# Decoder layer on one core: the transposes of the probabilities put in front of the query product in each attention unit

## The chip, the cores and the metric

One of the eight cores of a Trainium2 chip runs the whole program. The metric is the device time of one execution in microseconds (us). The time before is the median of three runs; the profile is one execution more.

## The reference

One decoder layer over 64 sequences of 64 tokens with 128 features, all in float32, in three parts, each added to its input and normalised:

```
x = layernorm(x + selective_scan_block(x))
x = layernorm(x + cross_attention(ctx, x))      # the change is here
x = layernorm(x + mixture_of_experts(x))        # 32 experts, 4 per token, and a shared one

def cross_attention(x, latents):                # 16 heads of 64
    x, lat = layer_norm(x, g_m, b_m), layer_norm(latents, g_l, b_l)
    q = lat @ Wq
    k, v = split(concatenate([x, lat]) @ Wkv)
    attn = softmax(q k^T / 8)
    return (attn v) @ Wout
```

## The kernel before, in words

Each engine has its own program, written out by hand: five functions that issue instructions in a fixed order and wait on semaphores that the others increment. A first phase does the scan block (to about 170 us), a second one the rest: the attention stage (to about 675 us), the routing of tokens to experts, the experts, and the final sums.

The attention stage works in 16 steps `k` of 4 sequences, with 8 units `u` in a step: one sequence and half of the heads each. The key and value weights are folded into the query and output weights, so that the tokens themselves (`kvT`, 128 features by 128 tokens, and `kvtok`, the same the other way round) serve as keys and values. For every engine the loop body `step` goes through slots `s` = 0 to 7, and what it does in a slot belongs to several units at once, so that the engines overlap. In slot `s` TensorE does, in this order:

- the scores of unit `s + 2` (L1082, tile `PA`): four products of 128 by 128, for `qT` and `kvT`;
- the product of the turned probabilities `pT` of unit `s` with the values `kvtok` (L1090, tile `PZ`);
- in slots 2, 3 and 5 two or four small products for the routing and the output of the step before;
- one piece of the query product (L941 in `query`, tile `PB`, first half): six products of 128 by 256 of the normalised latents with the folded weights, in three parts each (high by high, high by low, low by high). Piece `i` is done in slot `i + 1` for the next step, piece 7 in slot 0 of its own step. Piece 0, in slot 1, is the first to read the next step's `lat_hi` and `lat_lo` and waits for `s_ll` (L1107);
- the turn of the probabilities of unit `s + 1` (L1116, tile `PB`, second half): four transposes of `pnorm`, behind waits for `s_pn` (L1113) and `s_ptc` (L1114);
- in slot 0 the transposes of the next step's tokens (L1126), from which ScalarE makes `lat_hi` and `kvT` and VectorE `lat_lo`;
- the output projection of two heads (L1054 in `project`, tile `PU`), six products of 128 by 256.

What comes between the scores and the turn of a unit lies on three other engines. VectorE takes the negative maximum `nmx` (L1703) in the slot of the scores; ScalarE does four exponentials with their row sums (L1303); VectorE takes the reciprocal `rec` (L1742); GpSimd multiplies, `pnorm` (L1465), or from step 11 on VectorE does it itself (L1746). After the turn VectorE copies the result out, `pT` (L1722). VectorE's order in a slot is: in slot 1 first `lat_lo` (L1691); then `nmx` of unit `s + 2`, the low part of the output of unit `s - 1` (L1709), `pT` of unit `s + 1`, `rec` of unit `s + 2`, with pieces of the normalisation and of the routing before and behind `rec`. ScalarE's order is: the exponentials, the copy of the query piece `qT` (L945), the high part of the output (L1317), and in slot 0 `lat_hi` (L1321) and `kvT` (L1322). In steps 9 to 11 the first half of the tokens is ranked by expert on the way: TensorE multiplies the `mask` (L1043, L1046) into the bank of the token transposes, and VectorE copies the results out as `cnt` (L1569) and `place` (L1642).

Of the kernel before, what the change touches and what calls it, by code (L numbers as in the profile page):

```python
# [16 lines left out]
P = 128  # L17
# [27 lines left out]
def at_least(eng, sem, n):  # L45

    if not (isinstance(n, int) and n <= 0):
        eng.wait_ge(sem, n)
# [610 lines left out]
def back_phase(nc, ctx, t, w, ctx_in, xall, xs_rows, y_rows, out, bank, sems, rest, base):  # L659
# [39 lines left out]
    pr, pn = ([a.at(f"{n}{j}", [P, 4, P], two + 4096 * i + 2048 * j) for j in range(2)] for i, n in enumerate(("probs", "pnorm")))  # L699
# [71 lines left out]
    psT, psQ = (PB[:, j * MT:j * MT + MT] for j in range(2))  # L771
# [35 lines left out]
    def active(k):  # L807

        if not isinstance(k, int):
            return (True,) * 4  # L810
        return tuple(0 <= k + d < AS for d in (2, 1, 0, -1))

    def routed(k):

        return not isinstance(k, int) or k >= 2

    def unit(k, par, u):

        _, front, core, tail = active(k)
        if u >= UNITS:  # L820
            return k * UNITS + u, 1 - par, u - UNITS, front
        if u < 0:
            return k * UNITS + u, 1 - par, u + UNITS, tail
        return k * UNITS + u, par, u, core

    def piece(k, par, s):

        _, front, core, _ = active(k)
        return (k * UNITS + s + 7, 1 - par, s - 1, front) if s >= 1 else (k * UNITS + 7, par, 7, core)
# [106 lines left out]
    def query(pe, dst, p2, i):  # L936
        lh, ll = (rows2(m[p2][:, :]) for m in (lath, latl))
        for j in range(2):
            mh, ml = t["m_hi"][:, 2 * i + j, :], t["m_lo"][:, 2 * i + j, :]
            for m, (l, r) in enumerate(((mh, lh), (mh, ll), (ml, lh))):  # L940
                last = pe.matmul(dst[:, j * AT:j * AT + AT], l, r, start=(m == 0), stop=(m == 2))  # L941
        last.then_inc(s_qp, 1)
# [78 lines left out]
    def tensor(pe):  # L1021
        def route_x(k, front):
            if front is not None:
                pe.wait_ge(s_ll, k + 2 if front else AS)
                pe.wait_ge(s_kvT, k + 2 if front else AS)
            pe.wait_ge(s_x2s, 2 * (k - 1))
            for i in range(2):
                last = pe.transpose(psX[:, i * P:i * P + P], x2s[:, i, :], t["ident"][:, :])
            last.then_inc(s_rt, 1)

        def route_l(k):
            pe.wait_ge(s_rh, k - 1)
            for i in range(2):
                last = pe.matmul(psX[:, 256 + i * E:256 + (i + 1) * E], x2T[:, i * P:i * P + P], t["rT"][:, :], start=True, stop=True)
            last.then_inc(s_rlg, 1)
# [4 lines left out]
        def rank_all(g, bank):  # L1040
            pe.wait_ge(s_const, 4)
            pe.wait_ge(s_mk, RT // 2 * (g + 1))
            pe.matmul(bank[:, :], ones[:, :], chosen(g), start=True, stop=True).then_inc(s_rk, 1)  # L1043
# [4 lines left out]
        def project(hd):  # L1048

            for j in range(2):  # L1050
                nh, nl = t["n_hi"][:, hd + j, :], t["n_lo"][:, hd + j, :]
                o_hi, o_lo = (o[:, hd + j, :, :].rearrange("p b q -> p (b q)") for o in (oh, ol))
                for m, (l, r) in enumerate(((nh, o_hi), (nh, o_lo), (nl, o_hi))):
                    last = pe.matmul(psN[:, 0:AT], l, r, start=(hd + j == 0 and m == 0), stop=(hd + j == HEADS - 1 and m == 2))  # L1054
            last.then_inc(s_Np, 1)

        def finish(bank):

            for i in range(2):
                last = pe.transpose(bank[:, i * P:i * P + P], res[:, i * P:i * P + P], t["ident"][:, :])  # L1060
            last.then_inc(s_fp, 1)

        def step(k, par, first=0):
            prep, front, core, tail = active(k)
            for s in range(first, UNITS):

                if first and s == first:
                    pe.wait_ge(s_q, lead["pieces"])
                    pe.wait_ge(sems["dBu"], MS)
                if isinstance(k, int) and (k, s) == (0, 0):  # L1070
                    pe.wait_ge(sems["xcz"], MS)
                if isinstance(k, int) and (k, s) == (0, 4):
                    pe.wait_ge(sems["h"], MS)
                n, p2, u, there = unit(k, par, s + 2)
                if there:
                    b, g = u % AB, u // AB
                    pe.wait_ge(s_q, (n - u) + 4 * g + 4)
                    if u == 0:
                        pe.wait_ge(s_kvT, k + 2)
                    at_least(pe, s_P, n * 4 - 4)  # L1080
                    for c in range(4):
                        last = pe.matmul(psS[u % 2][:, c * P:c * P + P], qT[g][:, b, 2 * c:2 * c + 2, :].rearrange("p h q -> p (h q)"),  # L1082
                                         kvT[p2][:, b * P:b * P + P], start=True, stop=True)
                    last.then_inc(s_S, 1)

                n, p2, u, there = unit(k, par, s)
                if there:
                    pe.wait_ge(s_ptc, n + 1)
                    at_least(pe, s_ol, n - 1)
                    pe.matmul(psO[u % 2][:, :], kvtok[p2][:, u % AB, :], pt[u % 2][:, :], start=True, stop=True).then_inc(s_O, 1)  # L1090
                if s == 2 and routed(k):
                    route_x(k, front)
                if s == 3 and routed(k):
                    route_l(k)
                if s == 5 and tail:
                    pe.wait_ge(s_res, k)
                    if routed(k):
                        pe.wait_ge(s_L, k - 1)
                    else:
                        pe.wait_ge(s_ll, k + 2)  # L1100
                        pe.wait_ge(s_kvT, k + 2)
                    finish(psX)

                n, p2, i, there = piece(k, par, s)
                if there:
                    if i == 0:
                        pe.wait_ge(s_ll, k + 2)  # L1107
                    at_least(pe, s_q, n)
                    query(pe, psQ, p2, i)

                n, p2, u, there = unit(k, par, s + 1)
                if there:
                    pe.wait_ge(s_pn, n + 1)  # L1113
                    at_least(pe, s_ptc, n)  # L1114
                    for c in range(4):
                        last = pe.transpose(psT[:, c * P:c * P + P], pn[u % 2][:, c, :], t["ident"][:, :])  # L1116
                    last.then_inc(s_T, 1)
                if s == 0 and front:
                    pe.wait_ge(s_kvtok, k + 2)
                    at_least(pe, s_h, k - 1)  # L1120
                    if isinstance(k, int) and k == 10:
                        pe.wait_ge(s_lr, 1)
                    if isinstance(k, int) and k == 13:
                        pe.wait_ge(s_ee, 1)
                    for b in range(AB):
                        last = pe.transpose(psX[:, b * P:b * P + P], kvtok[1 - par][:, b, :], t["ident"][:, :])  # L1126
                    last.then_inc(s_kvp, 1)

                if core if s >= 4 else tail:
                    if s == 4:  # L1130
                        pe.wait_ge(s_ol, k * UNITS + 4)
                        at_least(pe, s_res, k)
                    if s == 0:
                        pe.wait_ge(s_ol, k * UNITS)
                    project((2 * s + 8) % HEADS)
                if isinstance(k, int) and k == 9:
                    if s == 6:
                        pe.wait_ge(s_h, k)
                        rank_all(0, psX)
                    if s == 7:  # L1140
                        pe.wait_ge(s_cnt, 1)
                        rank_low(0)
                if isinstance(k, int) and (k, s) == (12, 6):
                    pe.wait_ge(s_h, k)
                    pe.wait_ge(s_ei, 3)
                    pe.matmul(psX[0:1, 0:P], eidq[:, 0:1], t["ident"][:, :], start=True, stop=True).then_inc(s_ep, 1)
                if isinstance(k, int) and (k, s) == (-1, 6):
                    rest["state_rows"](pe, MS - 1)
                if isinstance(k, int) and (k, s) == (0, 0):
                    rest["output_rows"](pe, MS)  # L1150
# [905 lines left out]
```

## Time and profile before

| | us |
|---|---|
| median of the runs | 962.7 |
| lowest and highest run | 960.82, 965.58 |
| the profiled execution | 964.89 |
| its span, from the first to the last instruction | 962.7 |
| TensorE busy | 884.3 |
| VectorE busy | 712.8 |
| ScalarE busy | 609.5 |
| GpSimd busy | 459.9 |

In the rows PE is TensorE's products, PEld its weight loads, DVE VectorE, ACT ScalarE, POOL GpSimd and SP the queue that issues most transfers. A row of the timeline has the start and the duration in us, the engine, the line, the operation, the tile written and the tiles read, and their shapes; x8 stands for eight instructions in one row. In brackets stands how long the engine was idle before it and what it waited for. TensorE's products overlap, so the next row may start before the one above has ended.

### The profile page before, as it was taken

What the parts mean: (1) busy time and instruction counts of PE and PEld (TensorE: products, weight loads), DVE (VectorE), ACT (ScalarE), POOL (GpSimd) and SP (SyncE); (2) the same over time, 40 slices, a digit from 0 to 9 for tenths busy, and PEclk for the clock granted to TensorE, in tenths of its full rate; (3) what the DMA queues carried; (4) which work ended last, traced back from release to release, by engine and by line L of the source; (5) the groups of instructions that cost most, each with busy time, mean ns of one, the idle gap of its engine ahead of it and who ended that gap; (6) DMA issues with size and microseconds to landing.
All of it is one profiled execution on the core that took longest, in us unless ns stands there. A gap on an engine that the chain in (4) does not pass through costs nothing.

```text
span 962.7 us, 19660 instructions
## 1 busy us (share of the span) xinstructions
PE 884.3 (92%) x5992; PEld 746.7 (78%) x5992; DVE 712.8 (74%) x1732; ACT 609.5 (63%) x1807; POOL 459.9 (48%) x539
## 2 busy tenths in 40 slices
PE   6899998999999999999989999999799969999970
PEld 4566666788888888888877878887699969988770
DVE  3878998766677767777678888879786636886663
ACT  6757766687777777777756777766355535543324
POOL 3001004364344434444336664535277777767773
PEclk9999999999999999999999999999999989999995
DMA  9642300000000000000000150001657758861214
GB/s 287 237 182 98 120 1 12 12 12 8 5 13 11 11 0 11 11 12 12 2 12 12 32 173 23 27 26 34 185 161 214 214 151 218 220 179 48 53 46 117
DMA packets 86935, 77.07 MB, mean 80 GB/s; under 512 B 8785, under 2 KB 76753, under 8 KB 85969
## 3 DMA queue, kind: packets, MB, share of 16 engines
q1 hardware_dynamic: 78672, 59.43, 20.7%
q0 software_dynamic: 8192, 16.79, 6.4%
q8 instruction: 34, 0.56, 0.2%
q14 instruction: 37, 0.30, 0.1%
HBM read 38.44 MB, written 35.65 MB: 77 GB/s over the span
## 4 chain that ended last, share of the span: by engine, by line
PE 55%; DVE 12%; POOL 12%; issue 10%; ACT 9%; DMA 1%; DVEq 0%; SPq 0%; ACTq 0%; POOLq 0%
PE PA L1082 8%; PE PZ L1090 7%; POOL xs_rows L631 7%; PE PB L941 7%; PE PU L1054 6%; PE PB L1116 4%; ACT probs L1303 4%; POOL got L637 3%; PE PA L1205 2%; PE PZ L1205 2%; DVE nmx L1703 2%; PE PU L1219 2%; PE PA L372 2%; PE PB L341 2%; PE PZ L1173 2%
## 5 line engine op out<-in xcount | busy, mean ns | idle before, releaser
L1303 ACT ACTIVATE probs<-PA,nmx 128x128 f32<-128x128 f32 x512 | 181.5, 368 | 134.2 <-DVE nmx L1703 134.1
L1465 POOL TENSOR_TENSOR pnorm<-probs,rec 128x512 f32<-128x512 f32 x90 | 94.5, 1050 | 187.0 <-DVE rec L1742 186.9
L631 POOL DMA_INDIRECT xs_rows<-xall,rows x128 | 127.8, 998 | 43.7 <-issue 36.6
L637 POOL DMA_INDIRECT got<-y_rows,rows x128 | 127.7, 998 | 43.3 <-issue 37.5
L941 PE MATMUL PB<-lat_hi,m_parts 128*128 128x256 f32 x492 | 138.7, 344 | 4.6 <-DVE lat_lo L1691 4.3
L1082 PE MATMUL PA<-kvT,qT 128*128 128x128 f32 x1024 | 134.9, 274 | 0.0
L1090 PE MATMUL PZ<-pT,kvtok 128*128 128x512 f32 x256 | 131.9, 597 | 1.5 <-DVE pT L1722 1.4
L1722 DVE COPY pT<-PB 128x512 f32<-128x512 f32 x128 | 88.1, 688 | 55.1 <-PE PB L1116 54.6
L1082 PEld LDWEIGHTS PA<-kvT,qT 128*128 128x128 f32 x1024 | 125.1, 191 | 0.8 <-issue 0.5
L1054 PE MATMUL PU<-oT_hi,n_parts 128*128 128x256 f32 x512 | 122.6, 303 | 1.2 <-DVE oT_lo L1709 0.9
L941 PEld LDWEIGHTS PB<-lat_hi,m_parts 128*128 128x128 f32 x492 | 84.3, 189 | 32.7 <-issue 21.5
L1703 DVE TENSOR_REDUCE nmx<-PA 128x4 f32<-128x512 f32 x128 | 87.6, 685 | 26.7 <-PE PA L1082 25.3
L1303 ACT ACTIVATION_READ_ACCUMULATOR probs<-PA,nmx 128x1 f32 x512 | 104.7, 204 | 0.0
L1054 PEld LDWEIGHTS PU<-oT_hi,n_parts 128*128 128x128 f32 x512 | 87.8, 189 | 3.0 <-DVE oT_lo L1709 2.3
L1709 DVE TENSOR_TENSOR oT_lo<-PZ,oT_hi 128x512 fp32r<-128x512 f32 x127 | 86.4, 680 | 0.2 <-ACT oT_hi L1317 0.2
L1317 ACT ACTIVATE oT_hi<-PZ 128x512 fp32r<-128x512 f32 x128 | 79.2, 619 | 2.9 <-PE PZ L1090 2.9
L1116 PE MATMUL PB<-ident,pnorm 128*128 128x128 f32 x512 | 77.1, 273 | 3.0 <-POOL pnorm L1465 2.9
L1205 PE MATMUL PA<-x,w_now 128*128 128x128 f32 x384 | 75.9, 280 | 0.8 <-ACT x L1358 0.8
L1205 PE MATMUL PZ<-x,w_now 128*128 128x128 f32 x384 | 75.2, 278 | 0.0
L945 ACT ACTIVATE qT<-PB 128x512 f32<-128x512 f32 x123 | 75.0, 610 | 0.0
L1054 PE MATMUL PU<-oT_lo,n_parts 128*128 128x256 f32 x256 | 72.1, 282 | 0.0
L941 PE MATMUL PB<-lat_lo,m_parts 128*128 128x256 f32 x246 | 69.2, 281 | 0.0
(254 smaller groups left out, 1966.4 us busy)
## 6 DMA issues: line engine op xcount, KB each, us to landing
xs_rows<-zero_rows SPq DMA_DIRECT2D x24, 512.0 KB, 5.4
xj<-xs_rows SPq DMA_DIRECT2D x48, 256.0 KB
y_rows<-yj SPq DMA_DIRECT2D x48, 256.0 KB, 2.6
xin<-in_x_dram SPq DMA_DIRECT2D x8, 256.0 KB, 3.2
raw<-in_ctx_dram SPq DMA_DIRECT2D x32, 64.0 KB, 2.3
raw<-xall SPq DMA_DIRECT2D x32, 64.0 KB, 2.1
xs_rows<-xall,rows POOLq DMA_INDIRECT x128
w<-in_L_ffn_gate_w_dram SPq DMA_DIRECT2D x2, 1024.0 KB
```

The costliest lines, as they stand in the source:

```text
L631: pl.indirect_dma_start(xs_rows[g][:, :], bass.IndirectOffsetOnAxis(ap=rows[:, k, i:i + 1], axis=0), xall[:, i, :], None).then_inc(s_sc[g] ...
L637: pl.indirect_dma_start(got[:, i % GT * TOPK + k, :], None, y_rows[:, :], bass.IndirectOffsetOnAxis(ap=rows[:, k, i:i + 1], axis=0)).then_ ...
L941: last = pe.matmul(dst[:, j * AT:j * AT + AT], l, r, start=(m == 0), stop=(m == 2))
L1054: last = pe.matmul(psN[:, 0:AT], l, r, start=(hd + j == 0 and m == 0), stop=(hd + j == HEADS - 1 and m == 2))
L1082: last = pe.matmul(psS[u % 2][:, c * P:c * P + P], qT[g][:, b, 2 * c:2 * c + 2, :].rearrange("p h q -> p (h q)"), kvT[p2][:, b * P:b * P + ...
L1090: pe.matmul(psO[u % 2][:, :], kvtok[p2][:, u % AB, :], pt[u % 2][:, :], start=True, stop=True).then_inc(s_O, 1)
L1116: last = pe.transpose(psT[:, c * P:c * P + P], pn[u % 2][:, c, :], t["ident"][:, :])
L1205: last = pe.matmul(dst[j % 2][:, i * P:i * P + P], ws[j * G4 + i][:, lo:lo + P], x4[j % 2][:, i * P:i * P + P], start=True, stop=True)
L1303: act.activation(pr[u % 2][:, c, :], psS[u % 2][:, c * P:c * P + P], ACT.Exp, bias=nmx[u % 2][:, c:c + 1], accum_out=sm[u % 2][:, c:c + 1] ...
L1465: pl.tensor_tensor(pn[u % 2][:, :, :], pr[u % 2][:, :, :], rec[u % 2][:, :].rearrange("p (c o) -> p c o", o=1).broadcast_to([P, 4, P]), AL ...
L1703: dve.tensor_reduce(nmx[u % 2][:, :], psS[u % 2][:, :].rearrange("p (c m) -> p c m", m=P), AX.X, ALU.max, negate=True).then_inc(s_mx, 1)
L1722: dve.tensor_copy(pt[u % 2][:, :], psT[:, :]).then_inc(s_ptc, 1)
```

## The change

In the loop body of TensorE's attention step the block that turns the probabilities of unit `s + 1`, with its waits for `s_pn` and `s_ptc` and its increment of `s_T`, moves in front of the block that does a piece of the query product, with its waits for `s_ll` and `s_q` and its increment of `s_qp`. The programs of the other engines stay as they are.

```diff
--- before.py
+++ after.py
@@ -1101,13 +1101,6 @@
                         pe.wait_ge(s_kvT, k + 2)
                     finish(psX)
 
-                n, p2, i, there = piece(k, par, s)
-                if there:
-                    if i == 0:
-                        pe.wait_ge(s_ll, k + 2)
-                    at_least(pe, s_q, n)
-                    query(pe, psQ, p2, i)
-
                 n, p2, u, there = unit(k, par, s + 1)
                 if there:
                     pe.wait_ge(s_pn, n + 1)
@@ -1115,6 +1108,14 @@
                     for c in range(4):
                         last = pe.transpose(psT[:, c * P:c * P + P], pn[u % 2][:, c, :], t["ident"][:, :])
                     last.then_inc(s_T, 1)
+
+                n, p2, i, there = piece(k, par, s)
+                if there:
+                    if i == 0:
+                        pe.wait_ge(s_ll, k + 2)
+                    at_least(pe, s_q, n)
+                    query(pe, psQ, p2, i)
+
                 if s == 0 and front:
                     pe.wait_ge(s_kvtok, k + 2)
                     at_least(pe, s_h, k - 1)
```

## Rows read from the trace of the kernel before

**Rows 1.** Page, first part: engine, busy us (share of the span), number of instructions.

```profile
PE 884.3 (92%) x5992; PEld 746.7 (78%) x5992; DVE 712.8 (74%) x1732; ACT 609.5 (63%) x1807; POOL 459.9 (48%) x539
```

**Rows 2.** Chain that ended last, in order of time: start us, us, engine, tile, line.

```profile
247.16 0.98 PE PB L941 x6
...
627.15 0.98 PE PB L941 x6
```

**Rows 3.** Waits of TensorE over the span: us in total, times, longest us.

```profile
PE PB L941 <- DVE lat_lo L1691: 4.3, 12, 0.5
...
PE PU L1043 <- DVE mask L1553: 3.0, 2, 1.6
PE PB L1116 <- POOL pnorm L1465: 2.9, 4, 0.8
...
PE PU L1126 <- DVE place L1642: 1.5, 1, 1.5
...
PE PU L1046 <- DVE cnt L1569: 0.7, 1, 0.7
```

**Rows 4.** Timeline, TensorE, slots 5 to 7 of step 4: start us, us, engine, line, operation.

```profile
324.25 0.36 PE L941 MATMUL PB<-lat_hi,m_parts 128*128 128x256 f32 x1
...
325.05 0.60 PE L1116 MATMUL PB<-ident,pnorm 128*128 128x128 f32 x4
...
326.20 1.05 PE L1082 MATMUL PA<-kvT,qT 128*128 128x128 f32 x8
...
329.81 1.05 PE L1082 MATMUL PA<-kvT,qT 128*128 128x128 f32 x8
...
330.70 1.02 PE L1090 MATMUL PZ<-pT,kvtok 128*128 128x512 f32 x2
```

**Rows 5.** Timeline, TensorE, slot 1 of step 4, with the scores of slot 0.

```profile
302.55 1.05 PE L1082 MATMUL PA<-kvT,qT 128*128 128x128 f32 x8
...
306.60 1.05 PE L1082 MATMUL PA<-kvT,qT 128*128 128x128 f32 x8
...
307.49 1.02 PE L1090 MATMUL PZ<-pT,kvtok 128*128 128x512 f32 x2
...
308.89 0.38 PE L941 MATMUL PB<-lat_hi,m_parts 128*128 128x256 f32 x1 [0.37 <-DVE lat_lo L1691]
...
309.70 0.60 PE L1116 MATMUL PB<-ident,pnorm 128*128 128x128 f32 x4
...
310.05 0.36 PE L1054 MATMUL PU<-oT_hi,n_parts 128*128 128x256 f32 x1
...
310.85 1.05 PE L1082 MATMUL PA<-kvT,qT 128*128 128x128 f32 x8
```

**Rows 6.** Timeline, TensorE, a unit of the last step, which has no query piece.

```profile
666.09 1.02 PE L1090 MATMUL PZ<-pT,kvtok 128*128 128x512 f32 x2
666.95 0.60 PE L1116 MATMUL PB<-ident,pnorm 128*128 128x128 f32 x4
```

**Rows 7.** Timeline, VectorE, step 4: slots 0, 1, 5 and 6.

```profile
304.19 0.68 DVE L1703 TENSOR_REDUCE nmx<-PA 128x4 f32<-128x512 f32 x1
...
308.33 0.42 DVE L1691 TENSOR_TENSOR lat_lo<-PU,lat_hi 128x256 fp32r<-128x256 f32 x1 [1.54 <-ACT kvT L1322]
...
325.68 0.69 DVE L1722 COPY pT<-PB 128x512 f32<-128x512 f32 x1 [0.85 <-PE PB L1116]
...
326.62 0.17 DVE L1742 RECIPROCAL rec<-psum_row 128x4 f32<-128x4 f32 x1
...
328.11 0.68 DVE L1703 TENSOR_REDUCE nmx<-PA 128x4 f32<-128x512 f32 x1
```

**Rows 8.** Timeline, ScalarE, slot 5 of step 4: the last row of its exponentials.

```profile
325.57 0.21 ACT L1303 ACTIVATION_READ_ACCUMULATOR probs<-PA,nmx 128x1 f32 x1
```

**Rows 9.** Timeline, GpSimd, slots 5 and 7 of step 4.

```profile
323.55 1.04 POOL L1465 TENSOR_TENSOR pnorm<-probs,rec 128x512 f32<-128x512 f32 x1 [3.01 <-DVE rec L1742]
...
330.83 1.04 POOL L1465 TENSOR_TENSOR pnorm<-probs,rec 128x512 f32<-128x512 f32 x1 [1.50 <-DVE rec L1742]
```

## The prediction

> **What bounds the kernel now.** I write T for the four transposes of the probabilities (L1116), Q for a piece of the query product (L941), S for the scores (L1082), O for the product with the values (L1090) and J for the output projection (L1054). TensorE's order in a unit is S, O, Q, T, J; the change makes it S, O, T, Q, J. First the busy times: TensorE has 92% of the span [rows 1], so a change in the order of its own queue can only win back time in which it waits, or lose time by waiting more. Second the chain that ended last. Through the attention stage (about 180 to 675 us) it is TensorE almost throughout, and the longest pieces that leave a mark there are twelve Q blocks of about 0.98 us, one in nearly every attention step, the first at 247.16 and the last at 627.15 [rows 2]. The reader should see that the chain enters TensorE there from another engine. Third the waits of TensorE: Q behind `lat_lo` 4.3 us in 12 waits, T behind `pnorm` 2.9 us in 4, and three single waits of the routing in steps 9 and 10 (mask, `cnt`, `place`) [rows 3]. Everything else in the stage is TensorE streaming: a unit with no extra work takes 329.81 - 326.20 = 3.61 us from S to S [rows 4].
>
> Fourth the timeline of one step's second unit (slot 1), where Q is the first piece for the next step and needs `lat_lo`. From S at 306.60 to the next S at 310.85 it takes 4.25 us, 0.64 more than the 3.61; O starts at 307.49 and Q only at 308.89, 1.40 later [rows 4, 5]. T stands behind this stalled Q although its own input is long there.
>
> **What the change does to one unit.** Nothing is added or removed; T, its two waits and its increment go in front of Q and Q's waits. No DMA, no instruction of SP or GpSimd moves. Is the order itself dearer? In the last step there is no Q: O at 666.09, T at 666.95, so T may follow O directly after 0.86 us [rows 6]. Q took 325.05 - 324.25 = 0.80 us behind small transposes [rows 4], and T takes 310.05 - 309.70 = 0.35 [rows 5]. Behind O, Q's first weights are hidden and it costs about 0.1 less (the 3.61 us unit); J stands behind T today with the same start as Q will have, and will stand behind Q. So 0.86 + 0.35 + Q + J is the same sum in both orders and I take the pure order at zero; bounds are -0.1 and +0.1 us for a unit in which T's weights come late, over the few units of that kind.
>
> *Gain A, the wait for `lat_lo`.* T of slot 1 now runs inside the wait: 0.35 us a step, 12 steps, 4.2 us, if `lat_lo` comes no earlier. The whole 0.64 is won if it comes 0.29 earlier. Who is late there? `lat_lo` waits on VectorE 1.54 us for ScalarE's `kvT` [rows 7]; ScalarE does that behind this unit's exponentials, which wait for the maximum `nmx` on VectorE at 304.19. The scores were issued at 302.55 and last 1.05, so `nmx` could have started at 303.60: it is up to 0.59 late [rows 5, 7], because VectorE's queue was behind. And why is VectorE behind? Because it waits for T: in slot 5 the copy `pT` sat idle 0.85 us until T was done, started at 325.68, and everything behind it moved on: `rec` at 326.62, though the last exponential it needs had ended at 325.57 + 0.21 = 325.78, and then the next `nmx` at 328.11, though its scores (326.20 + 1.05) were there at 327.25 [rows 4, 7, 8]. T of slot 5 started at 325.05; in front of Q it can start at 324.25, 0.80 earlier. Then `rec` can go to 325.82, `nmx` to about 327.3, and the delay that VectorE carries into slots 6, 7 and 0 shrinks by 0.4 to 0.8 us. I carry 0.4 into slot 0, more than the 0.29 needed, so the whole 0.64 is taken: 12 x 0.64 = 7.7 us. Bounds: 4.2 below (fill alone), 9.2 above (this step's wait is listed with 0.37 us and the longest with 0.5 [rows 3, 5], so 0.13 more in each: 0.77 a step).
>
> *Loss, T waiting for `pnorm`.* This is the wait that takes the place of the old one. With T in front, TensorE reaches it one Q earlier, and behind T are queued Q, J and the next S. In slot 5 TensorE gets there at 324.25, and `pnorm` ended at 323.55 + 1.04 = 324.59: 0.39 late with 0.05 of handing over. In slot 7 TensorE arrives at 330.70 + 0.86 = 331.56 and `pnorm` ended at 330.83 + 1.04 = 331.87: 0.36 late [rows 4, 6, 9]. But `pnorm` waits for `rec` of the slot before, and `rec` is what stood behind `pT`: T 0.80 earlier in slot 5 brings `nmx`, the exponentials and so `rec` of slot 6 forward by up to 0.80, and the same in slot 4 brings the `rec` that slot 5 needs forward by some 0.6. The 0.39 and 0.36 then turn into arrivals in time. I leave 0.15 us a step for one slot that misses, in the 8 steps (2 to 9) in which GpSimd does the multiply and the rest is regular: -1.2 us. From the later steps on VectorE does it directly behind `rec`, and it is earlier. The nearest rows bound this loss between 0 and 0.75 us a step.
>
> *Gain B, the routing waits of steps 9 and 10.* The mask, `cnt` and `place` are made by VectorE behind a `pT` that waited for T. The mask wait is the shorter of two that add to 3.0 with 1.6 as the longest, so 1.4 us; `place` 1.5, `cnt` 0.7 [rows 3]. A `pT` that comes 0.7 earlier shortens the first and the last by 0.7 each, and `cnt` by 0.4: 1.8 us; bounds 0 and 3.6.
>
> *Start.* In the first units T waits for `pnorm` even behind Q, and Q no longer covers that: up to one Q (0.7) lost, partly given back by VectorE: -0.3 us.
>
> **Sum.** 7.7 - 1.2 + 1.8 - 0.3 = 8.0 us. The attention stage ends that much earlier, and all that follows (the second half's routing, the scatters on GpSimd, the experts) starts behind its end, so it arrives at the end in full. The profiled execution took 964.9 us with a span of 962.7, 2.2 lying around it; that is 2.2 above the median of the runs, 962.7. Against itself it would become a span of 954.7 and 956.9 in all; against the median I predict 954.7.
>
> **The rivals.**
>
> *Fill only.* VectorE's advance is eaten by its own work, `lat_lo` comes no earlier, and a few T wait: 4.2 - 1.2 - 0.3, so 960.0. For it: VectorE has real work in slots 5 to 7 besides waiting. Against it: the 0.85 us of idle time at `pT`, and `rec` starting 0.84 us after its exponentials.
>
> *Slower: T blocks the queue.* The place is T in slots 5 and 7. It decides if `pnorm` does not come earlier, that is if `rec` is held by something other than `pT`; from about 0.5 us of waiting per step the fill is spent. Price: (0.39 + 0.36) x 8 = 6.0 us, plus the 4 units where T waits today and loses Q's cover, 4 x 0.7 = 2.8, plus an allowance of 0.1 us in each of the 8 steps for the slots beside them, 0.8, less the fill of 4.2: 5.4 us, 968.1. For it: in step 10 GpSimd and VectorE are loaded with ranking, and the four waits of T are there today [rows 3]. Against it: the two rows above on `rec`.
> The Trainium skill, "TensorE: Matmul & The Clock Gate", section "The mechanism", speaks for this rival: it says that matmuls start and end strictly in program order and are not reordered. The trace agrees: Q at 308.89 held T back to 309.70 [rows 5]. By that rule alone every late `pnorm` is paid in full, and the time would be the 968 just worked out.
>
> *No effect.* TensorE is bound by streaming and the wait for `lat_lo` turns up again elsewhere in the unit, for instance at J or the next S: 962.7. Little speaks for it, since neither J nor S waits anywhere near there.
>
> **How the numbers follow.** Chances: forecast 0.62, fill only 0.20, no effect 0.06, slower 0.12. A measurement of this kernel can tell about 0.5%, 4.8 us, from no change. The forecast lies beyond that, fill only and no effect within. Faster 0.62, same 0.26, slower 0.12. The range reaches down to 950 (A at 9.2, B at 3.6, no loss: 12.8) and up to 963, which takes in fill only and no effect and leaves out the slower case.
>
> **What would show it.** Right: slot 1 falls from 4.25 to about 3.6 us and the `lat_lo` waits of TensorE are gone or a few tenths in all; the idle time of `pT` behind T falls from 0.85 in slot 5; `rec` there starts right behind the last exponential; `pnorm` waits at T stay under 3 to 4 us in total; units without extra work stay at 3.61; the time after the attention stage is the same as before. Wrong: waits of T for `pnorm` in slots 5 and 7 of every step (the slower rival), or Q in slot 1 still waiting at its old distance from S (fill only), or units at 3.7 (the order itself costs).

## The result, and the profile after

The changed kernel takes 954.96 us (median of 6 runs, 951.59 to 956.2), against 963.59 for the kernel before beside it (6 runs, 960.82 to 965.58): a ratio of 0.9908, 95% interval 0.9883 to 0.9933. That is 0.9% faster, and the whole interval lies beyond the half per cent that can be told from no change. The profiled execution took 956.2 us with a span of 954.1, 8.6 less than the 962.7 of the kernel before.

The letters T, Q, S, O, J are those of the prediction; T is now L1109, and a slot is the time from one S to the next. The page of the changed kernel: the busy times, the shares of the chain, and two groups of VectorE with the idle time just before them and what ended most of it.

```profile
PE 881.3 (92%) x5992; PEld 743.7 (78%) x5992; DVE 710.0 (74%) x1732; ACT 612.4 (64%) x1807; POOL 459.7 (48%) x539
...
PE 67%; POOL 13%; DVE 8%; issue 8%; ACT 3%; DMA 1%; SPq 0%; DVEq 0%; POOLq 0%; ACTq 0%
...
L1704 DVE TENSOR_REDUCE nmx<-PA 128x4 f32<-128x512 f32 x128 | 88.0, 688 | 52.8 <-PE PA L1082 52.2
...
L1723 DVE COPY pT<-PB 128x512 f32<-128x512 f32 x128 | 87.7, 685 | 11.3 <-PE PB L1109 10.1
```

The same for the kernel before, from its page:

```profile
PE 55%; DVE 12%; POOL 12%; issue 10%; ACT 9%; DMA 1%; DVEq 0%; SPq 0%; ACTq 0%; POOLq 0%
...
L1722 DVE COPY pT<-PB 128x512 f32<-128x512 f32 x128 | 88.1, 688 | 55.1 <-PE PB L1116 54.6
...
L1703 DVE TENSOR_REDUCE nmx<-PA 128x4 f32<-128x512 f32 x128 | 87.6, 685 | 26.7 <-PE PA L1082 25.3
```

These four group lines tell the mechanism best. The work of every engine is the same within 4 us [rows 1], and TensorE's share of the chain rose from 55% to 67%. What moved is where VectorE stands idle: it waited 55.1 us in front of `pT` for T, and now 11.3; in front of `nmx` it waited 26.7 us for the scores, and now 52.8. It has gone from running behind the scores to being ready for them. The waits of TensorE over the span (us in total, times, longest us) answer to [rows 3]:

```profile
PE PB L1109 <- POOL pnorm L1466: 4.9, 6, 2.1
...
PE PU L1043 <- DVE mask L1554: 2.3, 2, 1.6
...
PE PU L1127 <- DVE place L1643: 0.8, 1, 0.8
```

The 4.3 us behind `lat_lo` and the `cnt` wait are gone, mask and `place` are 0.7 shorter each, and T waits 2.0 us longer for `pnorm`. The one in slot 0 of step 0 grew from 0.81 to 2.08, two are new (0.29 in slot 3 of step 0, 0.37 in slot 2 of step 10), and the other three are within 0.07 of what they were. Now the timeline of TensorE in step 4: slot 1 with the S that ends it (compare [rows 5]), then T and the scores of slots 5 to 7 (compare [rows 4]).

```profile
307.00 1.05 PE L1082 MATMUL PA<-kvT,qT 128*128 128x128 f32 x8
307.89 1.02 PE L1090 MATMUL PZ<-pT,kvtok 128*128 128x512 f32 x2
308.75 0.60 PE L1109 MATMUL PB<-ident,pnorm 128*128 128x128 f32 x4
309.11 0.36 PE L941 MATMUL PB<-lat_hi,m_parts 128*128 128x256 f32 x1
...
310.62 1.05 PE L1082 MATMUL PA<-kvT,qT 128*128 128x128 f32 x8
...
324.16 0.60 PE L1109 MATMUL PB<-ident,pnorm 128*128 128x128 f32 x4
...
326.04 1.05 PE L1082 MATMUL PA<-kvT,qT 128*128 128x128 f32 x8
...
329.66 1.05 PE L1082 MATMUL PA<-kvT,qT 128*128 128x128 f32 x8
...
331.41 0.60 PE L1109 MATMUL PB<-ident,pnorm 128*128 128x128 f32 x4
```

Slot 1 takes 3.62 instead of 4.25, and Q starts behind T without a wait. Slot 6, which has no extra work, still takes 3.62. VectorE's timeline for the same step answers to [rows 7], ScalarE's last exponential of slot 5 to [rows 8], and GpSimd's to [rows 9]:

```profile
308.29 0.42 DVE L1692 TENSOR_TENSOR lat_lo<-PU,lat_hi 128x256 fp32r<-128x256 f32 x1 [1.54 <-ACT kvT L1323]
...
324.80 0.69 DVE L1723 COPY pT<-PB 128x512 f32<-128x512 f32 x1
...
325.74 0.17 DVE L1743 RECIPROCAL rec<-psum_row 128x4 f32<-128x4 f32 x1
...
327.23 0.69 DVE L1704 TENSOR_REDUCE nmx<-PA 128x4 f32<-128x512 f32 x1
```

```profile
325.40 0.22 ACT L1304 ACTIVATION_READ_ACCUMULATOR probs<-PA,nmx 128x1 f32 x1
```

```profile
322.67 1.04 POOL L1466 TENSOR_TENSOR pnorm<-probs,rec 128x512 f32<-128x512 f32 x1 [3.02 <-DVE rec L1743]
...
329.96 1.04 POOL L1466 TENSOR_TENSOR pnorm<-probs,rec 128x512 f32<-128x512 f32 x1 [1.24 <-DVE rec L1743]
```

In slot 5 no wait is listed in front of `pT` any more; `rec` starts 325.74 - (325.40 + 0.22) = 0.12 behind the last exponential, where it was 0.84 [rows 7, 8]; `nmx` of slot 6 starts 327.23 - 326.04 = 1.19 behind its S, where it was 1.91; `lat_lo` starts 308.29 - 307.00 = 1.29 behind the S of slot 1, where it was 1.73. `pnorm` ends at 322.67 + 1.04 = 323.71 and at 331.00, 0.45 and 0.41 before T of slots 5 and 7 starts. Before it would have been 0.39 and 0.36 too late [rows 4, 6, 9].

One stretch is longer. Slot 0 of step 0, TensorE, after the change (S, T, Q, the transposes of the tokens, the next S), and the windows of 2 us there (after the length: busy us and instructions of TensorE, its weight loads, VectorE, ScalarE and GpSimd; then the granted clock, DMA share, GB/s):

```profile
178.09 1.16 PE L1082 MATMUL PA<-kvT,qT 128*128 128x128 f32 x8
...
182.49 1.03 PE L1109 MATMUL PB<-ident,pnorm 128*128 128x128 f32 x4 [2.08 <-POOL pnorm L1466]
183.17 0.56 PE L941 MATMUL PB<-lat_hi,m_parts 128*128 128x256 f32 x1
...
184.60 1.05 PE L1127 MATMUL PU<-ident,kvtok 128*128 128x128 f32 x4
...
187.51 1.06 PE L1082 MATMUL PA<-kvT,qT 128*128 128x128 f32 x8
```

```profile
184.00:186.00 2.00, 2.00 (x11) 2.00 (x11) 0.34 (x2) 1.16 (x3) 1.04 (x1) 0.50 0.00 0
186.00:188.00 2.00, 2.00 (x20) 2.00 (x19) 0.42 (x1) 0.69 (x2) 0.00 (x0) 0.99 0.00 0
```

And the same slot of the kernel before, TensorE:

```profile
179.68 1.16 PE L1082 MATMUL PA<-kvT,qT 128*128 128x128 f32 x8
...
184.09 0.66 PE L1116 MATMUL PB<-ident,pnorm 128*128 128x128 f32 x4 [0.81 <-POOL pnorm L1465]
...
186.80 1.06 PE L1082 MATMUL PA<-kvT,qT 128*128 128x128 f32 x8
```

T starts 4.40 us behind S here and 4.41 before, because `pnorm` comes no earlier here. Before, Q ran inside that time; now Q stands behind it, T waits 2.08, and the granted clock then falls to 0.50, the lower of its two levels (1.2 GHz). The slot went from 7.12 to 9.42.

The whole stage, read from TensorE's timeline: for each kernel run on the chip, the sum over the slots named of its S-to-S distances, less the same sum of the kernel before (us). The routing is slots 6 and 7 of step 9 and slot 0 of step 10; the rows of steps 2 to 9 leave these out. The kernels in the columns are the experiments below.

| stretch | changed | slot1_only | all_but_slot1 | vector_held | start_old | changed_again | start_fill | best |
|---|---|---|---|---|---|---|---|---|
| slot 1, steps 2 to 9 | -4.76 | -3.56 | -3.60 | -4.78 | -4.77 | -4.77 | -4.79 | -4.78 |
| slot 1, steps 11 to 15 | -2.63 | -1.72 | -1.89 | -2.01 | -2.61 | -2.63 | -2.62 | -2.62 |
| slot 2, steps 2 to 9 | +0.54 | +1.55 | -0.01 | +1.90 | +0.53 | +0.52 | +0.51 | -0.06 |
| slots 4 to 7, steps 2 to 9 | +0.04 | +0.01 | +0.05 | +7.62 | +0.06 | +0.06 | +0.05 | +0.05 |
| routing | -2.12 | 0.00 | -2.13 | +0.07 | -2.13 | -2.13 | -2.13 | -2.14 |
| step 10, slots 1 to 7 | +0.58 | +0.01 | +0.63 | +2.72 | +0.58 | +0.58 | +0.59 | +0.36 |
| other slots, steps 11 to 15 | -2.55 | -0.34 | -2.86 | -0.91 | -2.59 | -2.60 | -2.57 | -2.60 |
| start (steps 0 and 1) | +2.94 | -0.07 | +2.97 | +3.44 | +0.62 | +1.32 | +1.32 | +0.30 |
| whole stage, first S to last S | -8.23 | -4.10 | -7.14 | +7.73 | -10.64 | -9.97 | -9.93 | -11.79 |

(Slots 0 and 3 of steps 2 to 9, each between -0.38 and +0.09 in every kernel, are in the last row only.) The same code repeats to about 0.05 us in nearly every row, so differences of 0.1 us can be read here, where the median of the whole time moves by some 2 us. Outside the stage the changed kernel's execution started its first S 1.6 us earlier and took 1.1 us longer behind the last S; that varies from execution to execution with no change in the code there (the stretch behind the stage ran from 3.0 us shorter to 1.1 longer in these runs).

### The profile page after: what moved, and what is told of

It reads as the page before. It is cut to its first block, busy times and chain, and to the rows that moved or that the text cites. A ratio compares the mean times of both kernels' runs of the same rounds, so it can differ in the third digit from the quotient of the medians.

```text
span 954.1 us, 19660 instructions
## 1 busy us (share of the span) xinstructions
PE 881.3 (92%) x5992; PEld 743.7 (78%) x5992; DVE 710.0 (74%) x1732; ACT 612.4 (64%) x1807; POOL 459.7 (48%) x539
## 4 chain that ended last, share of the span: by engine, by line
PE 67%; POOL 13%; DVE 8%; issue 8%; ACT 3%; DMA 1%; SPq 0%; DVEq 0%; POOLq 0%; ACTq 0%
PE PA L1082 10%; PE PZ L1090 10%; PE PU L1054 8%; PE PB L941 8%; POOL xs_rows L631 7%; PE PB L1109 5%; POOL got L637 3%; PE PA L372 2%; PE PA L1206 2%; PE PZ L1206 2%; PE PU L1220 2%; PE PB L341 2%; PE PZ L1174 2%; PE PA L1174 2%; PE PZ L279 2%
## 5 line engine op out<-in xcount | busy, mean ns | idle before, releaser
L1704 DVE TENSOR_REDUCE nmx<-PA 128x4 f32<-128x512 f32 x128 | 88.0, 688 | 52.8 <-PE PA L1082 52.2
L941 PE MATMUL PB<-lat_hi,m_parts 128*128 128x256 f32 x492 | 118.6, 303 | 0.0
L1054 PE MATMUL PU<-oT_hi,n_parts 128*128 128x256 f32 x512 | 114.3, 286 | 0.2
L1109 PEld LDWEIGHTS PB<-ident,pnorm 128*128 128x128 f32 x512 | 62.1, 143 | 53.0 <-issue 30.7
L1723 DVE COPY pT<-PB 128x512 f32<-128x512 f32 x128 | 87.7, 685 | 11.3 <-PE PB L1109 10.1
L1109 PE MATMUL PB<-ident,pnorm 128*128 128x128 f32 x512 | 78.6, 276 | 5.1 <-POOL pnorm L1466 4.9
```

Source lines behind the costliest of these rows:

```text
L1704: dve.tensor_reduce(nmx[u % 2][:, :], psS[u % 2][:, :].rearrange("p (c m) -> p c m", m=P), AX.X, ALU.max, negate=True).then_inc(s_mx, 1)
L1723: dve.tensor_copy(pt[u % 2][:, :], psT[:, :]).then_inc(s_ptc, 1)
```

## The experiments

The theory: the gain has two sources that overlap. T fills the wait for `lat_lo` in slot 1 (fill), and T ahead of Q in the other slots lets VectorE run ahead, so that `lat_lo`, `pnorm` and the routing's values come earlier (advance). The rivals: fill alone is the gain; or advance is no cause, and `pnorm` comes early for another reason.

For the order kernels the two blocks of the changed kernel were put into `turn_probs()` and `query_piece()`, and called in either order; only the condition differs.

### slot1_only: the new order in slot 1 alone

```diff
+                now = (k, s) if isinstance(k, int) else None
+                if s == 1:
+                    turn_probs()
+                    query_piece()
+                else:
+                    query_piece()
+                    turn_probs()
```

> The turn stands in front of the query piece in slot 1 of each step alone; in the seven other slots the old order. Theory (the gain has two parts, the turn that runs inside the wait for lat_lo, and VectorE freed earlier in slots 4 to 0, which makes lat_lo itself earlier): only the first part is left, 0.35 us in each of 12 steps. Slot 1 of step 4, from scores to scores, 3.90 us (4.25 before, 3.62 with the whole change), TensorE still waits for lat_lo there, the routing waits of steps 9 and 10 as before. 963.6 - 4.2 = 959.4 us. Rival (only the order in slot 1 counts, the other slots are neutral): slot 1 at 3.62 and the 12 x 0.62 us of it won, 956.2 us.

It took 958.92 us (7 runs, 957.03 to 961.28) against 963.83 (11 runs): ratio 0.995, interval 0.9931 to 0.9968. Its timeline of slot 1 of step 4, TensorE and then VectorE:

```profile
304.59 1.05 PE L1082 MATMUL PA<-kvT,qT 128*128 128x128 f32 x8
...
306.34 0.60 PE L1110 MATMUL PB<-ident,pnorm 128*128 128x128 f32 x4
306.87 0.38 PE L941 MATMUL PB<-lat_hi,m_parts 128*128 128x256 f32 x1
...
307.68 0.28 PE L1054 MATMUL PU<-oT_hi,n_parts 128*128 128x256 f32 x1
...
308.40 1.05 PE L1082 MATMUL PA<-kvT,qT 128*128 128x128 f32 x8
309.36 1.12 PE L1090 MATMUL PZ<-pT,kvtok 128*128 128x512 f32 x2
```

```profile
306.32 0.42 DVE L1702 TENSOR_TENSOR lat_lo<-PU,lat_hi 128x256 fp32r<-128x256 f32 x1 [1.54 <-ACT kvT L1333]
...
308.63 0.67 DVE L1733 COPY pT<-PB 128x512 f32<-128x512 f32 x1
```

`lat_lo` starts 306.32 - 304.59 = 1.73 behind S, as in the kernel before, and Q follows 306.87 - 304.59 = 2.28 behind S, also as before (2.29). The slot falls by 0.44, to 3.81, only because T is out of the way behind Q: 0.35 for T itself, and 0.08 because J takes 308.40 - 307.68 = 0.72 behind Q, where it took 310.85 - 310.05 = 0.80 behind T [rows 5]. Then slot 2 gives back 0.19 a step (+1.55 in the table): `pT` stands behind `lat_lo`, `nmx`, `oT_lo` and the statistics on VectorE, and ends at 308.63 + 0.67 = 309.30; O can start only then, 0.96 behind its S instead of 0.89, and takes 1.12 instead of 1.02 [rows 5]. The routing gains nothing. Fill alone is real, and is half of the result.

### all_but_slot1: the new order everywhere else

```diff
-                if s == 1:
+                if s != 1:
```

> The opposite: the turn in front in every slot but slot 1. Theory of two parts: lat_lo comes 0.43 us earlier, as the trace of the changed kernel has it, but the turn again stands behind the waiting piece; slot 1 of step 4 at about 3.8 us (0.2 of the 0.64 left), the three routing waits shorter by 0.7 us each; 12 x 0.43 = 5.2 won in slot 1, 2.1 in the routing, about 2 in the later steps, 3 lost in the first units and 0.6 elsewhere: 958 us. Rival (the fill is what wins): slot 1 stays near 4.25 and the time at 963 us or above.

It took 955.18 us (4 runs, 954.12 to 957.59): ratio 0.9903, interval 0.9876 to 0.993. Slot 1 of step 4 again, TensorE, then VectorE's `lat_lo`:

```profile
308.37 1.05 PE L1082 MATMUL PA<-kvT,qT 128*128 128x128 f32 x8
...
310.22 0.38 PE L941 MATMUL PB<-lat_hi,m_parts 128*128 128x256 f32 x1
...
312.19 1.05 PE L1082 MATMUL PA<-kvT,qT 128*128 128x128 f32 x8
```

```profile
309.67 0.42 DVE L1702 TENSOR_TENSOR lat_lo<-PU,lat_hi 128x256 fp32r<-128x256 f32 x1 [1.54 <-ACT kvT L1333]
```

In slot 1 TensorE has the old order, and yet `lat_lo` starts 309.67 - 308.37 = 1.30 behind S instead of 1.73: 0.43 earlier, made in the slots before. The slot is 3.82, 0.43 shorter. So each half alone wins some 0.43 to 0.44 of the slot's excess of 0.64, and both together win 0.63: they overlap, because what is left for the second is the 0.2 that the first leaves. Everything else of the change's result (routing, steps 11 to 15, the longer start) is here too, with advance alone. "Fill alone" is out, and the expectation of 958 was too careful: advance without fill keeps 7.14 of the stage's 8.23 us.

### vector_held: the changed kernel, with VectorE's head start taken away

VectorE's copy `pT` also waits for the query piece of its slot. Before the change it did so in effect, because T itself stood behind that piece.

```diff
                 if there:
                     dve.wait_ge(s_T, n + 1)
+                    q_n, _, _, q_there = piece(k, par, s)
+                    if q_there:
+                        dve.wait_ge(s_qp, q_n + 1)
                     at_least(dve, s_O, n - 1)
```

> The whole change on TensorE, and one added wait on VectorE: its copy pT waits until the query piece of the same slot is done, too, so that VectorE goes on as late as it did before the change. Theory (the change wins through VectorE's advance, and without it the turn waits for pnorm): the fill of 4.2 us stays, but the turn waits for pnorm about 0.4 us in slots 5 and 7 of steps 2 to 9 and more in step 10, units there of 4.0 to 4.2 us; 965 us, between 962 and 969. Rival (TensorE's own order makes the gain, VectorE is slack): 955 us as with the change.

It took 970.51 us (5 runs, 968.85 to 971.51): ratio 1.0067, interval 1.004 to 1.0093, slower than the kernel before. From its waits of TensorE, its timelines of VectorE (`pT` of slot 4, `rec` of slot 5), TensorE and GpSimd (slot 5):

```profile
PE PB L1109 <- POOL pnorm L1466: 8.4, 17, 2.1
```

```profile
326.83 0.69 DVE L1726 COPY pT<-PB 128x512 f32<-128x512 f32 x1 [0.78 <-PE PB L941]
...
328.30 0.16 DVE L1746 RECIPROCAL rec<-psum_row 128x4 f32<-128x4 f32 x1
```

```profile
327.34 1.05 PE L1082 MATMUL PA<-kvT,qT 128*128 128x128 f32 x8
...
329.63 0.66 PE L1109 MATMUL PB<-ident,pnorm 128*128 128x128 f32 x4 [0.15 <-POOL pnorm L1466]
```

```profile
328.53 1.04 POOL L1466 TENSOR_TENSOR pnorm<-probs,rec 128x512 f32<-128x512 f32 x1 [3.17 <-DVE rec L1746]
```

`pT` of slot 4 waits 0.78 for Q, `rec` stands behind it, `pnorm` ends at 328.53 + 1.04 = 329.57, and T follows it at 329.63. That end lies 329.57 - 327.34 = 2.23 behind the S of its slot, the same as in the kernel before (324.59, behind an S at 322.36); in the changed kernel it is 323.71 behind an S at 322.20, 1.51. Slots 5 and 7 of steps 2 to 9 grow by 2.73 and 2.85 us, 0.25 to 0.38 and 0.28 to 0.43 in each of their steps (slot 7 of step 9 is in the routing's row): about the 0.39 and 0.36 that the prediction read as T's lateness. The routing's gain is gone (+0.07). So it is the earlier end of `pT` that keeps the new wait away. The time beyond the expectation lies in slots 2, 4 and 6 of steps 2 to 9 (1.90 + 1.54 + 0.50), in step 10 (2.72) and at the start (3.44). Slot 1 has its gain here too; fill remains, and `lat_lo` of step 4 is 0.24 nearer to S than before. The longer slots in front may give VectorE that time; no run shows it.

### start_old: the changed kernel, with the old order in slot 0 of step 0

```diff
-                if s != 1:
+                if now != (0, 0):
```

> The change with one unit put back into the old order: slot 0 of step 0, where the turn waited 2.08 us for pnorm and the granted clock of TensorE was 0.50 to 0.57 from 182.4 to 186.0 afterwards. Theory (that one unit costs 2.3 us against the order before, 0.7 of it the query piece that no longer covers the wait, the rest the low clock behind the idle stretch): from the second scores of the stage to the fourth as before the change (7.1 us between the third and the second instead of 9.4), granted clock 1.00 there, 955.0 - 2.3 = 952.7 us. Rival (the loss comes back at the next wait, since VectorE and GpSimd set the pace there): 955 us.

It took 953.87 us (4 runs, 951.79 to 954.21): ratio 0.9886, interval 0.9857 to 0.9915. T waits 0.80 there, slot 0 of step 0 is back at 7.12 us and the clock stays at 1.00; the start costs 0.62 instead of 2.94, and the other rows of the table are those of the changed kernel. Between these two executions the 2.3 us are that one slot's order; the next run splits them.

### changed_again: the changed kernel once more

> The changed kernel once more, beside the next two on one chip: 955.0 us; the granted clock falls to 0.5 behind the turn of slot 0 in step 0, and the stretch from the third to the fourth scores of the attention stage takes 9.4 us.

It took 953.11 us (6 runs, 950.43 to 957.71) against 963.33 (11 runs): ratio 0.9908, interval 0.9885 to 0.9931, the same ratio as the first time. Its TensorE in slot 0 of step 0, and the window behind the wait:

```profile
182.64 0.66 PE L1109 MATMUL PB<-ident,pnorm 128*128 128x128 f32 x4 [2.08 <-POOL pnorm L1466]
```

```profile
184.00:186.00 2.00, 2.00 (x21) 2.00 (x19) 0.11 (x2) 1.85 (x4) 1.04 (x1) 1.00 0.00 0
```

The wait is the same 2.08, but the clock stayed at 1.00, against the expectation. The slot is 7.83: 0.71 more than before, one uncovered Q. So the start's loss splits: 0.71 for Q in every execution, 0.6 in slots 2 to 5 of step 0 (+0.26, +0.20, -0.15, +0.27), and a further 1.6 in those executions in which the clock falls.

### start_fill: two spare query pieces in front of the late T

The changed kernel, with the query piece computed two more times (12 products) in slot 0 of step 0, written where the real piece then overwrites them. (`query` also gets an argument that leaves out its increment of `s_qp`; that part of the edit is not shown.)

```diff
+                if isinstance(k, int) and (k, s) == (0, 0):
+                    pe.wait_ge(s_q, 7)
+                    for _ in range(2):
+                        query(pe, psQ, p2, 7, False)
```

> The changed kernel, with the query piece of slot 0 in step 0 computed two times more, into the same bank, in front of the turn (12 products, about 1.4 us, inside the 2.08 us in which TensorE waits there for pnorm); the copies are overwritten by the piece itself. Theory (behind the idle stretch the granted clock falls, and 1.5 of the 2.3 us lost in this unit are products at the lower level): the clock stays at 1.00, and the unit takes 7.1 + 0.7 for the piece that nothing covers any more + 0.1 = 7.9 us instead of 9.4; 1.5 us less than the changed kernel. Rival (the unit is long because the turn waits and everything stands behind it, not by the clock): the extra products change nothing, 9.4 us.

It took 953.21 us (5 runs, 950.8 to 953.47): ratio 0.9889, interval 0.9868 to 0.991. The slot is 7.83 at clock 1.00, as expected, but changed_again had the same without the filling, so this run does not show that filling keeps the clock up. It does show that TensorE could do two more pieces there for nothing: T's time is set by `pnorm` alone.

### best: the old order where T comes too early

The old order in slots 0, 2 and 3 of step 0, slot 2 of steps 2 to 9, and slot 2 of step 10; the new order everywhere else.

```diff
-                if now != (0, 0):
+                if not (now in ((0, 0), (0, 2), (0, 3), (10, 2)) or s == 2 and (now is None or 2 <= k <= 9)):
```

> The change without the units in which the turn waits: the old order in slots 0, 2 and 3 of step 0, in slot 2 of steps 2 to 9 and in slot 2 of step 10, the new order everywhere else. Theory: 2.3 + 0.5 us won in the start, 0.5 in the eight slots 2 (VectorE has room in slot 3 and does not pass on that its copy comes later), 0.6 in step 10; 3.9 us less than the changed kernel, 951.1 us. Rival (the old order in slot 2 hands VectorE's delay on, and the waits come back in slots 4 to 7): 953 us or more.

It took 950.84 us (6 runs, 949.1 to 955.01): ratio 0.9881, interval 0.9858 to 0.9905. The stage is 11.79 us shorter than before, against 9.97 for the changed kernel beside it: slot 2 gives back nothing (-0.06), the start costs 0.30, step 10 0.36. The median is 2.3 us under the changed kernel's on the same chip (953.11); the ratios' intervals overlap, so the whole time alone does not settle that, while the slots do show 1.8 us. The expectation was 3.9 less than the changed kernel. It counted the start with the lower clock, and the changed kernel beside it did not have that (1.6); and in step 10 slot 2 is back at 3.83, but slot 3 went from 4.02 to 4.38, so 0.2 was won there for 0.6. That 950.84 lies so near to the expected 951.1 is luck.

## Why the prediction came out as it did

The forecast was 954.7 against 962.7, 8.0 us less. The medians beside each other are 8.6 apart the first time, and 963.33 - 953.11 = 10.2 for changed_again.

**Gain A** was right in mechanism and size: -4.76 and -2.63 make 7.4 us in the slot 1 of the twelve steps that had the wait, for 7.7 predicted, and slot 1 of step 4 is 3.62. Both parts were seen alone: fill 0.44, for the 0.35 that the prediction took (it left out that J is 0.08 cheaper behind Q), and `lat_lo` 0.43 earlier (0.4 was carried into slot 0, 0.29 needed).

**The loss** had the right sign, and was half of its size and in another place: +0.54 in slot 2 (0.08 to 0.11 in each of steps 2 to 7; in step 4 `pnorm` ends at 312.57 and T starts at 312.62) for 1.2, and none in slots 5 and 7, where `pnorm` now comes 0.4 ahead.

**Gain B** was nearly right: 2.12 for 1.8. Mask and `place` gained 0.7 each as worked out; `cnt` gained all of its 0.7 where 0.4 was taken.

**The start** is the mis-sized term: -0.3 predicted, between -1.3 and -2.9 measured. The prediction said "up to one Q (0.7) lost, partly given back by VectorE". Q is lost in full (0.71): VectorE gives nothing back in slot 0 of step 0, since `pnorm` there ends as far behind S as before (T 4.40 behind S in both). Slots 2 to 5 lose 0.6 more, and the lower clock behind the new 2.08 us wait 1.6, when it comes.

**Not in the sum at all** were two pieces. Slots other than 1 of steps 11 to 15 won 2.55. Two rows of the kernel before show whence (waits of TensorE, 520 to 660 us):

```profile
PE PB L1116 <- POOL pnorm L1465: 1.4, 2, 0.7
PE PU L1054 <- DVE oT_lo L1709: 0.9, 4, 0.3
PE PZ L1090 <- DVE pT L1722: 0.2, 1, 0.2
```

After the change the two waits for `pnorm` are still there (one now lies at 517.92 us, in front of this stretch), and those of J and O are gone. J had waited for `oT_lo` in slot 0 of steps 11, 12 and 15 and in slot 4 of step 11, and O for `pT` in slot 7 of step 11. These five slots are 0.41 to 0.71 us shorter, 2.55 in all. That is more than the 1.1 listed, because a listed wait counts only from the end of the products before it: J of slot 0 of step 15 started 0.91 behind T, where 0.35 is usual, which is the slot's 0.56. The prediction put all this at nothing: it called everything else in the stage "TensorE streaming", and said that neither J nor S waits near there. With `pT` held (vector_held) only 0.91 of the 2.55 is left, so most of it comes from VectorE's advance; a prediction that followed `pT`'s lateness through to every later reader of VectorE would have had it. The second piece: step 10 lost 0.58, all of it in its slot 2, where T now waits 0.37 for `pnorm` (at 497.09 us) with Q uncovered behind it. The prediction read the chain as TensorE almost throughout the stage; TensorE's products hold some 60% of it there (180 to 675 us), and from 487.7 to 523.3 us, where step 10 lies, it follows GpSimd.

The stage came out at -8.23 for -8.0 because the missed gain of 2.55 paid for the missed 2.6 at the start. That is luck: in changed_again, where the clock did not fall, the same stage is at -9.97. The mechanism of both gains was right, but the total is better than its terms.

**The order itself** costs nothing, as taken: slots 4, 5, 6 and 7 of steps 2 to 9 differ by 0.00 to 0.03 us, each summed over its steps.

**The slower rival** is real where its condition holds: vector_held has it, at 970.5 for the 968.1 worked out. Its price in slots 5 and 7 was right (5.6 for 6.0); the allowance of 0.8 for the slots beside them was far too small (3.9), and so were the 2.8 for the places where T waits already (6.2 at the start and in step 10); the slots' gains were larger than the 4.2 set against it (7.7 in slot 1 and in steps 11 to 15). The slower time did not come for the change itself because the input of the block put first came earlier as well. The Trainium skill, "TensorE: Matmul & The Clock Gate", section "The mechanism", says that matmuls start and end in program order. The trace agrees on both sides: T at 329.63 held Q to 330.04 in vector_held, and in slot 0 of step 0 of the changed kernel Q waited the 2.08 us with T.

**Fill only** fell with all_but_slot1, and **no effect** with the first result.

## What to carry to other kernels

When two independent blocks stand one behind the other in an engine's queue, put first the one whose input comes earlier in that slot, and decide slot by slot: the same swap won 0.6 us in slot 1 and lost at least 0.7 in slot 0 of step 0. Look also at who reads each block: VectorE had been idle 55 us in front of `pT`, and letting it start earlier gave more (7.1 us of the stage with the new order in the other slots alone) than filling the wait that the change was aimed at (4.1 with the new order in slot 1 alone). It shows up at later readers of its queue. A quick reading is the idle time in front of two operations of the other engine, as it moves from one to the other.

## What the hardware showed that was not expected

Behind the wait of 2.08 us of TensorE in slot 0 of step 0 the granted clock fell to 0.50 (1.2 GHz) in three of the four traced executions that have this wait (changed, all_but_slot1, vector_held) and stayed at 1.00 in the fourth (changed_again). While it was down, four transposes of the tokens took 1.05 us instead of 0.60 and the slot cost 1.6 us more. Where the wait was 0.8 us (before, slot1_only, start_old, best) it stayed at 1.00 each time, as it did in start_fill, where the wait was filled. What decides between the two outcomes with the same wait was not settled.
